# A CIN/DLRM tower on one core: other block widths for the first two pairs, another top network, new tables of order

### What does this kernel compute?

```python
e = stack([tbl_f[ids[:, f]] for f in range(32)], axis=1)        # 512 x 32 x 16, gathered rows
x0 = xk = e
for W in (W0, W1, W2):                                          # 64 hidden rows each
    xk = relu(einsum('bmd,bhd,mhk->bkd', x0, xk, W))
    outs.append(sum(xk, axis=2))                                # sums over the 16 elements
h = concatenate(outs + [dense_ctx], axis=1)                     # 512 x (192 + 16)
h = maximum(h @ W_top1 + b_top1, 0)                             # 512 x 512
h = maximum(h @ W_top2 + b_top2, 0)                             # 512 x 256
y = h @ W_top3                                                  # 512 x 1
```

### What does the change do?

Pair 0 is now two quarter blocks (256 of the pair's 1024 columns each) and one half block (512); pair 1 is one full-width block, still direct. The order of the steps, the tiles given to GpSimd and the places of the gathers are set anew. At full width a direct block has one factor per buffer. In the top network the last sums are read by TensorE where they lie, in two row groups, instead of being copied by two transfers; the dense features have a product of their own ahead of the last sums; the second operations of bias and relu are shared between VectorE and ScalarE; the last product is written in four column groups, and SyncE stores the result in one transfer.

```diff
-BLOCKS = [(pair, half * N, N, half * GATHERS // 2, GATHERS // 2) for pair in range(2) for half in range(2)]
-BLOCKS += [(pair, 0, PAIR, 0, GATHERS) for pair in range(2, PAIRS)]
+BLOCKS = [(0, 0, N // 2, 0, GATHERS // 4), (0, N // 2, N // 2, GATHERS // 4, GATHERS // 4),
+          (0, N, N, GATHERS // 2, GATHERS // 2)]
+BLOCKS += [(pair, 0, PAIR, 0, GATHERS) for pair in range(1, PAIRS)]
...
-BEGUN = [(0, 0), (1, 0), (0, 1), (2, 0), (1, 1), (0, 2), (2, 1), (1, 2), (0, 3), (2, 2), (1, 3), (0, 4),
+BEGUN = [(0, 0), (0, 1), (1, 0), (1, 1), (0, 2), (2, 0), (2, 1), (1, 2), (0, 3), (2, 2), (1, 3), (0, 4),
...
-SPREAD = [(1, 0), (2, 0), (1, 1), (2, 1), (1, 2), (2, 2), (1, 3), (2, 3), (1, 7)]
-POOL_TILES = {(1, 0): 0, (2, 0): 0, (1, 1): 0, (2, 1): 0, (1, 2): 0, (2, 2): 4, (1, 3): 0, (2, 3): 4,
-              (1, 4): 4, (1, 5): 4, (2, 4): 2, (2, 5): 4, (1, 6): 4, (1, 7): 4, (2, 6): 5, (2, 7): 6,
-              (1, 8): 6, (1, 9): 6, (2, 8): 4, (2, 9): 3}
-FIRST_GATHERS = 27
-GATHERS_IN = {(2, 2): (43, 0, 0, 1), (0, 4): (12,), (2, 3): (0, 1, 0, 0), (1, 4): (4, 2, 1, 0),
-              (1, 5): (1, 1, 0, 2), (0, 6): (3,), (2, 4): (1, 1), (2, 5): (5, 2, 3, 1), (0, 7): (5,),
-              (1, 6): (3, 1, 2, 1), (1, 7): (0, 4, 0, 0), (2, 6): (1, 0, 0, 0, 0)}
+SPREAD = [(1, 0), (1, 1), (2, 0), (2, 1), (1, 2), (2, 2), (1, 3), (2, 3)]
+POOL_TILES = {(1, 0): 0, (1, 1): 0, (2, 0): 0, (2, 1): 0, (1, 2): 0, (2, 2): 0, (1, 3): 0, (2, 3): 2,
+              (1, 4): 5, (1, 5): 2, (2, 4): 4, (2, 5): 4, (1, 6): 3, (1, 7): 2, (2, 6): 5, (2, 7): 6,
+              (1, 8): 4, (1, 9): 6, (2, 8): 4, (2, 9): 3}
+FIRST_GATHERS = 32
+GATHERS_IN = {(0, 4): (41,), (2, 3): (6, 0), (0, 5): (5,), (1, 4): (0, 1, 3, 0, 0), (1, 5): (4, 0),
+              (0, 6): (4,), (2, 4): (0, 1, 2, 1), (0, 7): (1,), (2, 5): (7, 0, 1, 0), (1, 6): (0, 0, 3),
+              (1, 7): (1, 8), (2, 6): (4, 3, 0, 0, 0)}
...
-DIRECT_FACTORS = [(OWN, 0), (1, 2), (3, ACROSS)]
+def direct_factors(b):
+    if BLOCKS[b][2] == PAIR:
+        return [(OWN,), *((t,) for t in range(L0TILES)), (ACROSS,)]
+    return [(OWN, 0), (1, 2), (3, ACROSS)]
...
-            sp.dma_start(wt1d_sb[0:HID + DIM, :], wt1[2 * HID:3 * HID + DIM, :]).then_inc(top_in, 16)
-            sp.dma_start(stack2[HID:HID + DIM, :], dense).then_inc(top_in, 16)
+            for ab in range(2):
+                sp.dma_start(wt1c_sb[ab * HID:(ab + 1) * HID, :], wt1[2 * HID:3 * HID, :]).then_inc(top_in, 16)
+            sp.dma_start(dense_sb, dense).then_inc(top_in, 16)
+            sp.dma_start(wt1_dense_sb, wt1_dense).then_inc(top_in, 16)
...
-            sp.wait_ge(sums_done, len(ORDER))
-            for ab in range(2):
-                sp.dma_start(stack2[0:HID, ab * half_cols:(ab + 1) * half_cols],
-                             feats[2][ab * HID:(ab + 1) * HID, :, :].rearrange("p c j -> p (c j)")) \
-                  .then_inc(stack2_in, 16)
+            sp.wait_ge(y_done, 1)
+            sp.dma_start(out.rearrange("(h c a j) o -> a h (o c) j", h=2, a=2, j=CHUNK), y_sb[0::HROWS, :]) \
+              .then_inc(out_done, 16)
...
+            def top1_half(m, ab):
+                row = slice(ab * HID, (ab + 1) * HID)
+                sums = feats[2][row, :, :].rearrange("p c j -> p (c j)")
+                return nc.tensor.matmul(top1_bank(m)[:, half_batch(ab)], wt1c_sb[row, m * P:(m + 1) * P], sums,
+                                        start=False, stop=(m + ab) % 2 == 1)
...
-            pe.wait_ge(stack2_in, 32)
-            for m in range(F_TOP1 // P):
-                nc.tensor.matmul(top1_bank(m), wt1d_sb[0:HID + DIM, m * P:(m + 1) * P], stack2[0:HID + DIM, :],
-                                 start=False, stop=True).then_inc(top1_ps, 1)
+            for m in range(F_TOP1 // P):
+                row = slice(m * HROWS, (m + 1) * HROWS)
+                nc.tensor.matmul(top1_bank(m), wt1_dense_sb[row, :], dense_sb[row, :], start=False, stop=False)
+            pe.wait_ge(sums_done, len(ORDER))
+            for m in range(0, F_TOP1 // P, 2):
+                for ab in range(2):
+                    top1_half(m + ab, ab).then_inc(top1_wave, 1)
+            for m in range(0, F_TOP1 // P, 2):
+                pe.wait_ge(top1_wave, m + 2)
+                for ab in range(2):
+                    top1_half(m + 1 - ab, ab).then_inc(top1_ps, 1)
...
-                last = nc.tensor.matmul(acc[0:1, 0, :], wt3_sb[:, m:m + 1], top2[:, m, :],
-                                        start=m == 0, stop=m == F_TOP2 // P - 1)
+                for n in range(BATCH // P):
+                    if n % 2 == 0:
+                        pe.wait_ge(top2_done[m][n // 2], 1)
+                    last = nc.tensor.matmul(acc[n * HROWS:n * HROWS + 1, 0, 0:P], wt3_sb[:, m:m + 1],
+                                            top2[:, m, n * P:(n + 1) * P],
+                                            start=m == 0, stop=m == F_TOP2 // P - 1)
```

More of the change, by code:

```diff
@@ L26 @@
 F_TOP1, F_TOP2 = 512, 256
-BLOCKS = [(pair, half * N, N, half * GATHERS // 2, GATHERS // 2) for pair in range(2) for half in range(2)]
-BLOCKS += [(pair, 0, PAIR, 0, GATHERS) for pair in range(2, PAIRS)]
+TOP_LOADS = 9 * 16
+BLOCKS = [(0, 0, N // 2, 0, GATHERS // 4), (0, N // 2, N // 2, GATHERS // 4, GATHERS // 4),
+          (0, N, N, GATHERS // 2, GATHERS // 2)]
+BLOCKS += [(pair, 0, PAIR, 0, GATHERS) for pair in range(1, PAIRS)]
 LAST = len(BLOCKS) - 1
@@ L46, in turn @@
     return sum(1 for a in range(b) if stream(a) == stream(b))
-BEGUN = [(0, 0), (1, 0), (0, 1), (2, 0), (1, 1), (0, 2), (2, 1), (1, 2), (0, 3), (2, 2), (1, 3), (0, 4),
-         (2, 3), (0, 5), (1, 4), (1, 5), (0, 6), (2, 4), (2, 5), (0, 7), (1, 6), (1, 7), (2, 6), (0, 8),
+BEGUN = [(0, 0), (0, 1), (1, 0), (1, 1), (0, 2), (2, 0), (2, 1), (1, 2), (0, 3), (2, 2), (1, 3), (0, 4),
+         (2, 3), (0, 5), (1, 4), (1, 5), (0, 6), (2, 4), (0, 7), (2, 5), (1, 6), (1, 7), (2, 6), (0, 8),
          (2, 7), (0, 9), (1, 8), (1, 9), (2, 8), (2, 9)]
@@ L96, in vector_units @@
         if b in DIRECT:
+            if BLOCKS[b][2] == PAIR:
+                return [(0, t, 1) for t in range(L0TILES + 1)]
             return [(0, 0, 1), (0, 1, 2), (0, 3, 1), (0, L0TILES, 1)]
         return [(0, 0, 2), (0, 2, 2)]
-    units = [(0, t, 2) for t in range(0, TILES, 2)] if b in DIRECT else [(0, 0, 3), (0, 3, 3), (0, 6, 2)]
+    units = [(0, 0, 3), (0, 3, 3), (0, 6, 2)] if BLOCKS[b][2] == PAIR else [(0, t, 2) for t in range(0, TILES, 2)]
     t = 0
@@ L164, in tensor_program @@
             program.insert(at, (step, "spread", g))
-            if spread_from_gathered(step):
+            if spread_from_gathered(step) and direct_factors(step[1])[g] != (ACROSS,):
                 program.insert(at - 1 if step == BEGUN[0] and g == 1 else at, (step, "wave", g))
@@ L197, in factor_entry, with factor_entries, factor_used @@
     if spread_from_gathered(step):
-        g = next(e for e, held in enumerate(DIRECT_FACTORS) if t in held)
+        g = next(e for e, held in enumerate(direct_factors(step[1])) if t in held)
     return step, g
[L203 to L207, removed]
+def factor_entries():
+    entries = []
+    for step, u in VECTOR:
+        if spread_from_gathered(step) and u == 0:
+            entries.append((step, 0))
+        entries.append(factor_entry(step, u))
+    return list(dict.fromkeys(entries))
+FACTORS = factor_entries()
+def factor_used(entry):
+    return max((i + 1 for i, (step, u) in enumerate(VECTOR) if factor_entry(step, u) == entry),
+               default=VECTOR.index((entry[0], 0)) + 1)
+FACTOR_USED = [factor_used(entry) for entry in FACTORS]
 def factor_free(entry):
@@ L319, with cin_dlrm @@
 assert [step for what, step, g in SCALAR if what == "copy"] == COPIED
-def cin_dlrm(nc, table, ids, first_row, unit, turned, across, w0a, w0b, w0c, w1, w2, wt1, bt1, wt2, bt2, wt3, dense, out):
+def cin_dlrm(nc, table, ids, first_row, unit, turned, across, w0a, w0b, w0c, w1, w2, wt1, bt1, wt2,
+             bt2, wt3, wt1_dense, dense, out):
     with ExitStack() as ctx:
@@ L366, in cin_dlrm @@
         wt1_sb = rotated[0][:, 0, 0:F_TOP1]
-        wt1d_sb = rotated[0][:, 0, F_TOP1:2 * F_TOP1]
+        wt1c_sb = rotated[0][:, 0, F_TOP1:2 * F_TOP1]
         wt2_sb = rotated[0][:, 1, :].rearrange("p (m n) -> p m n", n=F_TOP2)
         stack01 = rotated[0][:, 2, 0:BATCH]
-        stack2 = rotated[0][:, 2, BATCH:2 * BATCH]
+        dense_sb = rotated[0][:, 2, BATCH:2 * BATCH]
+        wt1_dense_sb = rotated[0][:, 3, 0:P]
         top1 = vz[:, 0:2, :].rearrange("p a (m n) -> p (a m) n", n=BATCH)
         top2 = vz[:, 2, :].rearrange("p (m n) -> p m n", n=BATCH)
-        y_sb = vz[0:1, 3, 0:BATCH]
+        y_sb = vz[:, 3, 0:P]
         factor = [ps(f"factor{n}", [P, 2, N]) for n in range(FRING)]
@@ L388, in cin_dlrm @@
         wave_done, own_copied = sem("wave_done"), sem("own_copied")
-        top_in, stack01_in, stack2_in = sem("top_in"), sem("stack01_in"), sem("stack2_in")
+        top_in, stack01_in = sem("top_in"), sem("stack01_in")
```

(97 more changed lines are left out.)

### Where does the old version spend its time?

One profiled execution on the slowest core, in us unless ns is written; L12 is line 12 of the kernel. 1 busy time (PEld: TensorE's weight loads), 2 busy tenths in 40 slices (PEclk: granted clock), 3 DMA queues, 4 the chain that ended last, 5 costly groups with the idle time before them and its releaser, 6 DMA issues.

```text
span 442.8 us, 4769 instructions
## 1 busy us (share of the span) xinstructions
PE 327.2 (74%) x1856; PEld 141.2 (32%) x1856; DVE 275.2 (62%) x170; ACT 54.1 (12%) x73; POOL 259.5 (59%) x199
## 2 busy tenths in 40 slices
PE   5400000137989999918999998989999999799996
PEld 5400000023545545504433332422233333233331
DVE  0000000026779797728999999996997988788800
ACT  1000000000000001100302203200203220302031
POOL 5777777400130001861997888889997975995100
PEclk9855555558999999987999999998999999899999
DMA  5357562000170002980797689896728989613000
GB/s 176 88 173 208 151 158 68 5 1 0 45 227 8 1 1 79 304 257 1 192 314 220 226 245 352 273 311 196 234 61 279 326 321 323 204 24 84 1 12 0
DMA packets 32383, 68.09 MB, mean 154 GB/s; under 512 B 5513, under 2 KB 12041, under 8 KB 32361
## 3 DMA queue, kind: packets, MB, share of 16 engines
q1 hardware_dynamic: 21896, 55.19, 37.2%
q10 hardware_dynamic: 6368, 11.54, 9.8%
q0 software_dynamic: 4096, 1.06, 2.8%
HBM read 54.01 MB, written 1.84 MB: 126 GB/s over the span
## 4 chain that ended last, share of the span: by engine, by line
PE 46%; another core or an unknown queue 20%; DVE 11%; issue 9%; DMA 6%; POOL 5%; ACT 1%; ACTq 1%; SPq 1%; DVEq 0%; POOLq 0%
PE acc L842 34%; DVE vz L647 11%; DMA fields_sb<-fields 5%; PE factor L809 3%; POOL gathered L569 2%; PE acc L850 2%; POOL pz L595 2%; PE factor L787 2%; PE factor L876 2%; PE factor L870 1%; DVE feats L677 1%; PE acc L838 1%; ACTq L743 1%; DMA across_sb<-in_across 1%
## 5 line engine op out<-in xcount | busy, mean ns | idle before, releaser
L647 DVE TENSOR_TENSOR vz<-fields_sb,factor 128x1024 f32<-128x1024 f32 (+3 forms) x111 | 224.9, 2070 | 37.1 <-PE acc L842 12.5
L842 PE MATMUL acc<-vz,w_sb 128*64 128x512 f32 (+1 forms) x1200 | 227.6, 514 | 22.9 <-DVE vz L647 16.3
L595 POOL TENSOR_TENSOR pz<-fields_sb,hidden 128x1024 f32<-128x1024 f32 (+1 forms) x60 | 132.5, 2233 | 77.8 <-ACT hidden L715 59.8
L569 POOL DMA_INDIRECT gathered<-in_table,index x128 | 122.1, 954 | 71.1 <-DVE vz L658 35.8
L842 PEld LDWEIGHTS acc<-vz,w_sb 128*64 128x64 f32 x1200 | 85.7, 141 | 147.2 <-issue 101.1
L664 DVE TENSOR_TENSOR vz<-own,factor 128x512 f32<-128x512 f32 x8 | 5.5, 687 | 97.8 <-ACT own L707 91.5
L842 PE MATMUL acc<-pz,w_sb 128*64 128x512 f32 (+1 forms) x240 | 57.5, 571 | 3.2 <-POOL pz L595 3.2
L809 PE MATMUL factor<-gathered,unit_sb 32*128 32x128 f32 x32 | 4.2, 342 | 62.9 <-remote 62.3
L732 ACT ACTIVATE relu_out<-acc 128x512 f32<-128x512 f32 (+1 forms) x30 | 15.3, 511 | 140.5 <-PE acc L842 105.8
L701 ACT ACTIVATE factor<-hidden 128x1024 f32<-128x1024 f32 x22 | 22.5, 1027 | 76.8 <-DMA hidden<-relu_out 56.7
L842 PEld LDWEIGHTS acc<-pz,w_sb 128*64 128x64 f32 x240 | 17.3, 137 | 35.6 <-issue 23.0
(11 more groups left out here) (28 smaller groups left out, 60.8 us busy)
## 6 DMA issues: line engine op xcount, KB each, us to landing
fields_sb<-fields SPq DMA_DIRECT2D x48, 512.0 KB
rotated<-fields SPq DMA_DIRECT2D x24, 512.0 KB
hidden<-relu_out ACTq DMA_DIRECT2D x44, 256.0 KB
fields_sb<-fields SPq DMA_DIRECT2D x32, 256.0 KB
own<-fields SPq DMA_DIRECT2D x6, 512.0 KB, 6.0
gathered<-in_table,index POOLq DMA_INDIRECT x128
fields<-gathered SPq DMA_DIRECT2D x12, 128.0 KB
w_sb<-in_w SPq DMA_DIRECT2D x2, 512.0 KB
```

The lines of the kernel that those rows point to most:

```text
L569: nc.gpsimd.indirect_dma_start(gathered[:, pair % GRING, j, :], None, table, bass.IndirectOffsetOnAxis(ap=index[:, i:i + 1], axis=0)).then ...
L595: nc.gpsimd.tensor_tensor(pz[:, at % PRING, 0:cols], fields[s][:, t, col:col + cols], hidden_of(step, g), ALU.mult).then_inc(pz_ready, 1)
L647: nc.vector.tensor_tensor(vz[:, at:at + nt, 0:cols].rearrange("p t (a n) -> p t a n", n=half), src[:, t:t + nt, col:col + cols].rearrange( ...
L842: last = nc.tensor.matmul(acc_of(step, ab), w_sb[layer][:, kt, :], z[:, ab * half:(ab + 1) * half], start=start and j == 0, stop=stop and ...
```

### How long did it take before?

| | |
|---|---|
| time, median of 3 runs (lowest, highest) | 440.01 us (436.87, 441.53) |
| profiled execution: its own time, its span | 444.65 us, 442.8 us |
| TensorE matmul busy | 327.2 us, 74% of the span |
| VectorE busy | 275.2 us, 62% |
| GpSimd busy | 259.5 us, 59% |
| ScalarE busy | 54.1 us, 12% |
| mean DMA rate over the span | 154 GB/s |

### What happened to the run time?

The kernel now needs 3.0% more time.

The changed kernel takes 453.41 us (median of 10 runs, 449.75 to 457.02) against 440.43 us of the kernel before (10 runs on the same chip): 1.0298 of it, 95% interval 1.0254 to 1.0342. It is slower by 13 us. The profiled execution took 457.65 us (span 455.8 us), longer than the median, so its stretches run somewhat long.

A forecast was written before the change was run, and what follows sets the result against it. The prediction tied the early stall to GpSimd's 64 gathers, saw TensorE busy 56.94 of 60 us from 200 us on, and the end all on the chain. 440 less 5 (end) less about 2 gave 433 us, range 421 to 443.

The forecast's parts named there:

- twice as many small instructions: Pair 0's two quarters: twice as many small instructions as before, priced at 0 to 3 us against the change.
- The quarters do not start sooner: Start: quarters begin about as late as the half did, since the run of 64 gathers stays; counted 0.
- Pair 1 at full width: Pair 1: at full width it has half as many small instructions, 0 to 4 us for the change.
- new tables: Tables set anew: they move waits among engines that have slack, 0 to 3 us for the change.
- the 2 us counted on: The sum's gain besides the end's 5 us: about 2 us off 440 us.
- The work from 240 us on: From 200 us on TensorE is busy 56.94 of 60 us, and that work stays.
- six more full tiles on VectorE: VectorE's path: about 1.7 us an instruction, some 10 us, giving 445 us; slower by over 1% had chance 0.17.
- The end: End, all on the chain: transfers, first layer and last product together save about 5.6 us, of which 5 counted.
- The first layer's last part: Top network at the end: the first layer's 3.70 us should halve, saving 1.8 us.
- the last product: End of the chain: the last product in four column groups saves perhaps 1.3 of 1.82 us.

### Why was the prediction wrong?

The forecast was 433 us, as the sum of nothing at the start, 5 us gained at the end and about 2 us gained between. The kernel took 453.4 us.

- **Main cause: two quarter blocks in place of a half block cost 16.8 us.** With pair 0 put back into two half blocks, in their old order, and all else of the change kept, the kernel took 0.9919 of the time before instead of 1.0298. This is the term that failed: the prediction priced the quarters' "twice as many small instructions" at 0 to 3 us, from a count. It did not ask which engine bounds that stretch; in pair 0 it is TensorE: with quarters it is busy 34.35 of 35.40 us up to its stall in the second gather run. It had no term for a lower clock or for more idle time in pair 0.
- **What a quarter doubles is instructions whose time hardly falls with their columns.** TensorE was busy 78.55 us instead of 66.34 in the stretch of pair 0. Eight records of factor products (the trace has two for each product) take 0.67 us at full clock with 64 columns and with 128. Each has 128 weight columns to load, and the trace shows 181 to 187 ns for such a load at its shortest and in the median. The Trainium skill, "TensorE: Matmul & The Clock Gate", section "LDWEIGHTS (loading the stationary operand)", says that a load's time goes by the weight's columns and that 32 rows load no faster than 128; the traces agree: a load of 128 rows and 128 columns took 186 and 190 ns. That the load is what sets the equal 0.67 us was not tried by itself. With the factor products of pair 0 cut into column halves, half blocks kept, the kernel went from 0.9919 to 1.0136: 9.6 us by the medians, 5.9 us between the two profiles, of which 3.7 us lie before the first contraction.
- **The 16.8 us are not split by a run; the traces allow an estimate.** From the first contraction to pair 0's last relu it took 95.6 us with quarters and 79.2 with halves. TensorE's idle time is 5.2 us of these 16.4 (18.9 against 13.7). With quarters it was busy 30.0 us at half clock (the lower of its two granted clocks) and 46.7 at full clock, with halves 15.2 and 50.3. A piece of work took 0.6 as long at full clock as at half (eight records of factor products 0.67 against 1.12 us, twelve of contraction products with 128 columns 0.88 against 1.48). By that estimate the lower clock costs about 6 us, and about 5 us would be there at one clock too. With extra products that kept TensorE busy until pair 0 began, its work at half clock fell only to 24.3 us and pair 0 took 93.2 us: 2.4 us less, where the estimate gives 2.3. Why the clock was lower for longer with quarters stays open.
- **The quarters do not start sooner: right, and for the reason given.** The prediction counted 0 here, since the run of 64 gathers stays whole. The first contraction was at 98.97 us; in the kernel before it was at 98.28. With GpSimd stopped after the quarters' own 8 gathers it was at 17.91 us, and the kernel took 1.0067 of the time before instead of 1.0298. One reading was loose: the second of the two waits (81.67 to 94.41 us in the kernel before) does not coincide with the run of gathers, but outlasts it by some 10 us.
- **Pair 1 at full width, 0 to 4 us for it, and new tables, 0 to 3 us: next to nothing.** The new top network alone took 0.9894 of the time before; with both of these added and the halves kept, 0.9919. So the 2 us counted on do not show. The work from 240 us on kept its pace, as the prediction said: the changed kernel is 16.4 us behind at the relu of layer 0 of pair 3, 15.85 us at the last.
- **The rival named, six more full tiles on VectorE, did not act.** The kernel with half blocks has the same tiles and lost nothing. Its price was too high as well: 1.7 us is the mean of VectorE's instructions, which work one to three tiles each, and one tile took 1.21 us, so six are about 7 us and not 10. The kernel did become slower, but by another way.
- **The end: 5 us counted, 4.7 us measured** (1.9 to 7.5) with the new top network alone. Between the two traces it is 2.9 us. The first layer's last part fell from 3.70 to 1.55 us, more than was counted; the last product from 1.82 to 0.95, less. What the sum left out is 3.63 us of products with the earlier sums, which used to run beside the transfers, and 1.07 us with the dense features: both now stand on the chain after the last contraction. So the agreement of 5 and 4.7 is in part luck.

The gather run at 128 to 147 us leaves TensorE idle for some 17 us, but such a stall is not new with the change: the kernel before has two (one of 3.5 us after 125 us and one of 9.9 us after 188 us), and the kernel with half blocks, which is not slower, idles 8.7 us in its own. What is longer here is within the 5 us of idle time above. With those gathers moved behind later products, the changed kernel took 1.0078 of the time before, 9.7 us less than without.

### What carries over to other kernels?

Before cutting a block to start sooner, find in the trace what the start waits for, and price the smaller block in the engine that bounds that stretch, product by product: here one that loads 128 weight columns for 64 moving ones cost as much as for 128. Then see at which clock the trace shows that stretch, before and after. A long row of gathers from GpSimd is a cost on TensorE's path; break it where TensorE has work, but watch GpSimd's own products, whose delay took back more than half of such a gain here. A transfer that is taken away uncovers the work that ran beside it.

### What did the runs show of the hardware?

A row of indirect gathers from GpSimd (one each 1.25 us) holds TensorE up, though no product reads what is being gathered. In the first run of 64, with 172 extra products in TensorE's program that wait for nothing and that nobody reads, the trace's records of them (two for each) came one in 2.1 to 3.1 us; at the same half clock after the run it was one in 0.8 us, at full clock one in 0.43 us. The signals come late, too: in the kernel before, the products of the first factors began by 15.97 us, and the semaphore that the last of them raises is recorded at 80.40 us, the next one (17.92 us) at 94.42 us, some 10 us after the last gather was issued. VectorE's signals to TensorE passed in such a run: in the changed kernel a product that ended at 141.59 us released a contraction at 141.65 us, amid gathers. The stalls began after 4 to 10 gathers in a row; with up to 6 between products of GpSimd at 200 to 250 us, where the later run was moved, no such stall was seen, and 8 in a row at 319 us in the changed kernel, with DMA 80% busy, left TensorE busy 10.95 of 12 us. What decides between these was not tried.

A busy TensorE was not always granted the full clock. With the extra products it was full for 143 us while these ran, each with 512 columns; it fell to half 4.6 us after the quarters' first contraction, in which TensorE, with products of 64 and 128 columns, was busy 4.39 of 4.58 us, and stayed there for 10.24 us, all of them busy.
